# Order of the projection/expert matmuls and the output matmuls within a group, in a vision-transformer kernel

## The diff under test

In each group the call that issues the projection, route, gate or expert part moves from ahead of the group's output matmuls to behind them. Nothing is added or taken away.

```diff
                         if i == SECOND:
                             background_over(1)
+                        for k in GROUP_STRIPS[i]:
+                            pv(b, h, k)
                         if i in c_at:
                             background(i)
-                        for k in GROUP_STRIPS[i]:
-                            pv(b, h, k)
                         if (h, i) == MAXIMA_AT:
                             if b < B - 1:
                                 with pe.If(needed > 0):
                                     wait_apart(pe, o_out[1], HEADS * b + h + 1, passed)
                                     maxima(following(b))
                     background_over(0)
```

## The program it belongs to

```python
h = concatenate([cls_tok, tok(x)], axis=1)               # 8 x 3138 x 128
# attention, for each of 8 heads of 16
qkv  = layernorm(h) @ Wqkv.T + bqkv                      # q and k rotated by rope
attn = softmax(einsum('bhqd,bhkd->bhqk', q, k) * 16 ** -0.5)
out  = einsum('bhqk,bhkd->bhqd', attn, v)
h = h + out @ Wproj.T + bproj                            # "project"
# expert layer
x2 = layernorm(h)
s  = softmax(mean(x2, axis=1) @ Wg + bg)                 # "route": one expert an image
h  = h + max(s) * (x2 @ We[argmax(s)] + be[argmax(s)])   # "gate", "expert"
```

## Where the time went without the edit

| | before |
|---|---|
| median of 3 runs | 4754.26 us (4751.6 to 4754.54) |
| profiled execution, its own time | 4752.44 us |
| span of its profile | 4750.7 us |
| TensorE busy | 4552.9 us (96%) |
| ScalarE busy | 4561.3 us (96%) |
| VectorE busy | 1182.9 us (25%) |
| ScalarE, exponentials (L759), x4992 | 4536.3 us |
| TensorE, scores (L1287), x13120 | 2116.5 us |
| TensorE, outputs (L1310), x27136 | 2462.3 us |
| TensorE, projection (L1223), x1584 | 82.8 us |
| TensorE, expert (L1223), x1584 | 82.4 us |

### Profiler output for the unedited kernel

One profiled execution on the slowest core, in us unless ns is written; L12 is line 12 of the kernel. 1 busy time (PEld: TensorE's weight loads), 2 busy tenths in 40 slices (PEclk: granted clock), 3 DMA queues, 4 the chain that ended last, 5 costly groups with the idle time before them and its releaser, 6 DMA issues.

```text
span 4750.7 us, 109396 instructions
## 1 busy us (share of the span) xinstructions
PE 4552.9 (96%) x44812; PEld 2274.9 (48%) x44812; DVE 1182.9 (25%) x2712; ACT 4561.3 (96%) x5055; POOL 77.5 (2%) x90
## 2 busy tenths in 40 slices
PE   5999999999999999999999999999999999999994
PEld 3454444554445444454445544455444554444442
DVE  5113001242013511144012430133301342001314
ACT  2999999999999999999999999999999999999992
POOL 2000000000000000000000000000000000000000
PEclk6999999999999999999999999999999999999996
DMA  5433333443244333443235333253233343243122
GB/s 150 82 65 91 51 52 64 109 90 51 51 86 111 66 59 59 101 88 76 53 59 118 75 71 58 57 114 95 41 67 72 100 92 51 44 81 66 29 40 64
DMA packets 135100, 350.38 MB, mean 74 GB/s; under 512 B 22885, under 2 KB 95391, under 8 KB 121055
## 3 DMA queue, kind: packets, MB, share of 16 engines
q1 hardware_dynamic: 134556, 343.01, 35.4%
HBM read 221.74 MB, written 118.77 MB: 72 GB/s over the span
## 4 chain that ended last, share of the span: by engine, by line
PE 45%; ACT 44%; issue 9%; DVE 2%; DMA 1%; SPq 1%; DVEq 0%; ACTq 0%
ACT E L759 44%; PE PO L1310 22%; PE S L1287 18%; PE PO L1223 2%; PE PO L1200 1%; PE PO L1193 1%; PE PO L1190 0%; PE S L1350 0%; SPq L573 0%; DVE PARTS L1100 0%; DVE STATS L799 0%; DMA DX<-r_scratch 0%; PE S L1235 0%; DVE XN L824 0%; DVE E L1099 0%
## 5 line engine op out<-in xcount | busy, mean ns | idle before, releaser
L759 ACT ACTIVATE E<-S 128x1008 f32<-128x1008 f32 x4992 | 4536.3, 1067 | 20.9 <-PE S L1287 15.4
L1310 PE MATMUL PO<-E,VX 128*32 128x393 f32 (+4 forms) x27136 | 2462.3, 480 | 0.0
L1287 PE MATMUL S<-QA,KA 50*128 50x504 f32 (+29 forms) x13120 | 2116.5, 396 | 90.4 <-ACT E L759 43.5
L1287 PEld LDWEIGHTS S<-QA,KA 50*128 50x128 f32 x13120 | 1215.8, 182 | 1320.2 <-ACT E L759 1178.5
L1310 PEld LDWEIGHTS PO<-E,VX 128*32 128x32 f32 x27136 | 825.1, 109 | 928.1 <-issue 437.4
L1013 DVE COPY OB<-PO 128x393 f32<-128x393 f32 x128 | 72.7, 568 | 1081.7 <-PE PO L1310 1076.7
L864 DVE TENSOR_TENSOR VRES<-PO,BV 128x512 f32<-128x512 f32 (+1 forms) x56 | 35.4, 634 | 485.2 <-PE PO L1193 485.2
L1006 DVE SCALAR_TENSOR_TENSOR VRES<-PO,gcol,VRES 128x512 f32<-128x512 f32 (+1 forms) x56 | 38.6, 693 | 447.2 <-PE PO L1223 446.9
L842 DVE COPY H<-PO 128x512 f32<-128x512 f32 (+1 forms) x49 | 31.1, 634 | 441.6 <-PE PO L1190 441.6
L983 DVE TENSOR_TENSOR VRES<-PO,H 128x512 f32<-128x512 f32 (+1 forms) x56 | 35.4, 633 | 413.2 <-PE PO L1223 413.1
L878 DVE TENSOR_SCALAR QB<-PO,BQK 128x448 f32<-128x448 f32 (+1 forms) x98 | 67.1, 685 | 258.4 <-PE PO L1200 258.4
(11 more groups left out here) (138 smaller groups left out, 1082.7 us busy)
## 6 DMA issues: line engine op xcount, KB each, us to landing
QA<-qk_scratch SPq DMA_DIRECT2D x378, 196.1 KB
KA<-qk_scratch SPq DMA_DIRECT2D x378, 196.1 KB
qk_scratch<-PARTS SPq DMA_DIRECT2D x96, 448.0 KB, 3.0
o_scratch<-OB SPq DMA_DIRECT2D x128, 196.5 KB, 2.1
v_scratch<-VRES SPq DMA_DIRECT2D x32, 400.0 KB, 2.4
VH<-v_scratch SPq DMA_DIRECT2D x64, 200.0 KB, 3.0
DX<-r_scratch SPq DMA_DIRECT2D x48, 196.5 KB
XN<-o_scratch SPq DMA_DIRECT2D x48, 196.5 KB
```

The costliest lines, as they stand in the source:

```text
L759: nc.scalar.activation(E[:, at:at + UW].rearrange("p (n w) -> p n w", w=BW), S[u % SLOTS][:, :, 0:BW], ACT.Exp, scale=SCALE).then_inc(prob ...
L1287: last = nc.tensor.matmul(S[u % SLOTS][0:r, n, at:at + w], KA[par][rows_, kt * P:kt * P + r].bitcast(F32R), QA[par][rows_, q0:q0 + w].bitc ...
L1310: last = nc.tensor.matmul(PO[half][32 * j:32 * j + 32, to:to + c1 - c0], VX[par][0:r, kt, :], E[0:r, c0 % EW:c0 % EW + c1 - c0], start=kt ...
```

## On the chip

Change in run time: +0.27%.

| | before | after |
|---|---|---|
| median | 4753.57 us (4751.27 to 4754.93, 10 runs) | 4765.78 us (4764.8 to 4768.21, 10 runs) |
| profiled execution, its own time | 4752.44 us | 4768.21 us |
| span of its profile | 4750.7 us | 4766.4 us |

The change made the kernel 12.2 us slower: ratio 1.0027, with a 95% interval of 1.0017 to 1.0037.

What follows compares the result with a forecast made beforehand. ScalarE, at 0.906 us a unit of scores, was taken to bound the kernel. One stall of 1.0 us in each of seven images added 7 us to 4754, giving 4761 us; range 4754 to 4772 us, 8 times in 10.

Steps and rivals of the forecast that it cites:

- ScalarE sets the pace, so nothing can be won: Steady part: ScalarE busy 598.76 of 600 us, so a smoother TensorE can give back at most the 3.7 us of waits.
- The stall at the end of head 6: Last group of head 6: TensorE waits for VectorE to empty the bank, scores about 1.0 us late, 7 us over seven images.
- No wait elsewhere: In most groups, the part behind the outputs brings no wait and delays the next scores no more than before.
- VectorE has three units of scores to empty a bank: Reason given why in most groups no wait comes with the part behind the outputs.
- one place differs: Only the last group of head 6, with its last expert part, was said to gain a wait: about 1.0 us an image.
- Small losses could add up: About 350 groups hold a moved part; 10 ns lost in each would be 3.5 us.
- The way to the faster side: Outputs 0.25 us earlier free buffers, removing 3.7 us of waits, head 6 stall partly hidden: about 4751 us; over 0.2% faster 0.03.

## Looking back

### Why the prediction was right in kind and too small in size

**ScalarE sets the pace, so nothing can be won.** Right. ScalarE takes a unit of scores every 0.906 us, and in the whole steady part it waited only 3.7 us. With the new order in all groups but three an image the kernel took 4752.86 us beside 4753.67 us before: no gain.

**The main cause.** The 12.2 us come from three groups an image, about 20 of some 360 groups with a moved part: the last group of head 6 and two groups of head 4. In each, TensorE soon needs the PSUM bank that the part has just filled, and VectorE needs about 0.7 us to empty it. Ahead of the outputs the part left VectorE 1.5 us of output matmuls to do so; behind them there is less to cover it: nothing at the end of head 6, and two units of scores in head 4. With the part put back ahead of the outputs in these three groups alone the loss was gone (4752.86 us), and with the part moved behind them in these three alone it was all there (4766.29 us).

**The stall at the end of head 6: 7 x 1.0 us.** Right in place and size. TensorE waited 1.0 us there in each of seven images, and ScalarE's starts lost 7.4 us. Putting the part back there alone gave 7.7 us. Making VectorE's step 0.53 us longer made that place 0.53 us longer, so the stall is VectorE's time. There was no slack, as the prediction had read: the scores came 1.0 us late, and ScalarE lost 1.05 us an image.

**No wait elsewhere: "VectorE has three units of scores to empty a bank", and "one place differs".** This is the step that failed: three places an image differ. The step holds where the next user of the bank is the next moved part, which stands behind the outputs too, so that the distance doesn't change. But where a projection piece ends and a key piece of the next image follows, the next user stands ahead of the group's third unit of scores and did not move. Between them were outputs and two units of scores; the outputs went, and two units were left. In the second image the part ended near 976.4 us, VectorE worked from 976.48 to 977.17, and the key part, with two units of scores issued, waited until 977.32. With no slack in a group of two strips, ScalarE lost 0.5 us at each of two places in head 4, 5.9 us over six images. Putting the parts back there alone gave 7.0 us (5.9 us by the trace). With the key part one group later, at one of the two places, that place's loss went from 2.96 us to nothing. So the sum had one term of 7 us and lacked another of about 6 us. By the traces the two make 13.3 us, against 12.2 us measured; half of the difference is a single gap of 0.6 us that the trace of before has and the one after has not.

The same wait arises once more, in group 22 of head 3, and costs nothing; that group has one strip of outputs instead of two, which is the likely reason and was not tested. A count of waits (18 of 0.2 us, 3.4 us) would have mis-sized the term in both directions: a third of them is free, and the other twelve (2.4 us) cost 5.9 us.

**"Small losses could add up", 10 ns a group.** They don't: the kernel with only three groups an image in the old order was not slower than before (ratio 0.9999, 0.9989 to 1.0009).

**The way to the faster side**, earlier outputs that remove the 3.7 us of waits, didn't happen: those 3.7 us in 21 waits are there in the kernel with the new order in all but three groups an image. Nor was the stall at the end of head 6 partly hidden.

**The range and the chances.** The 4765.8 us lie within the stated 4754 to 4772 us, but no cost named in the prediction is what filled the gap above 4761 us: its only candidate was a small loss in every group, and that isn't there. That the range held is in part luck. The kernel came out 0.27% slower, which had been given 0.40, while a time within 0.2% had been given 0.57; the interval of the ratio, 1.0017 to 1.0037, reaches to either side of 0.2%.

### What to carry to other kernels

When work is moved later in an engine's order, go through every reader and every next user of what it writes, whatever kind of work it is, and compare the distance that is left with the time of the engine that releases it. Places where two kinds of background work hand over a buffer, and waits at loop ends, are the first to look at; a handful of such places can be the whole cost, while the same move is free in all others. Size a stall by the start-to-start gaps of the engine that sets the pace, not by its idle time or by the waits of the other engine: pipelined instructions hide part of a gap, and slack hides a whole wait.

### What the runs showed of the hardware

A stall of TensorE can cost more than its length through the engine's clock. In the kernel with VectorE's longer step TensorE stood 1.5 us in each of seven images. In four of them (not in the other three) the granted clock fell from 2.4 to 1.2 GHz for a short while behind it. The windows of that kernel around the stall in the third image, and around that in the fourth image, where it didn't fall (TensorE's clock is the third number from the end):

```profile
1746.00:1750.00 4.00, 2.84 (x31) 1.25 (x31) 1.09 (x2) 3.31 (x4) 0.00 (x0) 1.00 0.00 0
1750.00:1752.00 2.00, 1.66 (x16) 0.87 (x20) 0.67 (x2) 1.10 (x2) 0.00 (x0) 0.95 0.18 59
1752.00:1754.00 2.00, 2.00 (x15) 0.74 (x13) 0.00 (x0) 1.71 (x2) 0.00 (x0) 0.50 0.54 166
1754.00:1756.00 2.00, 2.00 (x21) 1.12 (x23) 0.00 (x0) 1.60 (x2) 0.52 (x1) 0.70 1.16 206
2318.00:2320.00 2.00, 2.00 (x27) 1.01 (x23) 0.00 (x0) 2.00 (x3) 0.00 (x0) 1.00 0.03 8
2320.00:2322.00 2.00, 1.01 (x20) 0.33 (x12) 0.92 (x2) 1.49 (x2) 0.00 (x0) 1.00 0.00 0
2322.00:2324.00 2.00, 1.49 (x16) 0.82 (x16) 0.84 (x2) 0.92 (x2) 0.00 (x0) 1.00 0.05 20
```

The outputs behind the stall, 16 matmuls, took 2.37 us instead of 1.58 us, and ScalarE waited another 0.69 us, as this kernel's timeline shows:

```profile
1751.25 2.37 PE L1312 MATMUL PO<-E,VX 128*32 128x393 f32 x16
...
1754.40 1.91 ACT L759 ACTIVATE E<-S 128x1008 f32<-128x1008 f32 x2 [0.69 <-PE S L1289]
```

Such an image took 572.1 to 572.4 us instead of 571.2 us, about 0.9 to 1.2 us more. Behind the stalls of 1.0 us of the changed kernel the clock stayed at 2.4 GHz in all seven images of the trace, and so it did in the traces of the three other kernels with this stall (head 4 put back, only the three groups changed, key part later): 28 stalls and no fall. Why four of the seven longer stalls had one and three had none, no run shows.

The clock at the start varies likewise. The changed kernel's profiled execution, the slowest of its ten, still ran at the lower clock while its first scores were taken:

```profile
116.00:122.00 6.00, 6.00 (x43) 2.91 (x45) 0.00 (x0) 4.05 (x6) 0.00 (x0) 0.62 0.68 244
```

In the same stretch the profiled execution before was granted 1.00 and took 8 units instead of 6. This goes with the 2.5 us in the first head: the profiles of two of the experiments have both (end of head 6 put back, VectorE longer) and the other four have neither, so it isn't the change's.
